# Square sums on GpSimd and a new order for the first block's attention in a feed-forward, attention, feed-forward layer

**Profile.** One profiled execution on the slowest core, in us unless ns is written; L12 is line 12 of the kernel. 1 busy time (PEld: TensorE's weight loads), 2 busy tenths in 40 slices (PEclk: granted clock), 3 DMA queues, 4 the chain that ended last, 5 costly groups with the idle time before them and its releaser, 6 DMA issues.

```text
span 4320.3 us, 84144 instructions; the slowest of 8 cores (4309.6 to 4320.3 us)
## 1 busy us (share of the span) xinstructions
PE 4176.7 (97%) x34982; PEld 3598.4 (83%) x34982; DVE 2406.4 (56%) x3029; ACT 1320.2 (31%) x2061; POOL 2.3 (0%) x17
## 2 busy tenths in 40 slices
PE   3789999999999999999999999999999999999999
PEld 2667788888888888888888888888888888888878
DVE  6767655455555555655556555555555556555462
ACT  3641333232232322333232232322333222232312
POOL 0000000000000000000000000000000000000000
PEclk9899999999999999999999999999999999999999
DMA  7510000000000000000000000000000000000000
GB/s 233 185 60 1 1 30 1 30 1 24 8 1 31 1 30 1 1 30 1 30 1 20 12 1 30 1 30 1 1 30 1 30 1 15 16 2 21 1 11 11
DMA packets 54794, 101.86 MB, mean 24 GB/s; under 512 B 1168, under 2 KB 50320, under 8 KB 51856
## 3 DMA queue, kind: packets, MB, share of 16 engines
q1 hardware_dynamic: 54416, 96.47, 7.0%
HBM read 79.69 MB, written 16.78 MB: 22 GB/s over the span
## 4 chain that ended last, share of the span: by engine, by line
PE 82%; issue 6%; DVE 5%; ACT 4%; DMA 2%; SPq 0%; DVEq 0%; ACTq 0%; another core or an unknown queue 0%
PE bank L1205 19%; PE bank L1206 19%; PE bank L1184 16%; PE bank L1185 16%; PE bank L1234 5%; PE bank L1262 5%; DVE g_l L410 2%; ACT g L950 1%; DMA up<-wupP 1%; PE bank L1152 1%; ACT g_h L954 1%; PE bank L1246 1%; ACT g L929 1%; ACT L950 1%; DMA dn<-wdnP 0%
## 5 line engine op out<-in xcount | busy, mean ns | idle before, releaser
L1184 PE MATMUL bank<-xn_h,w8u 128*128 128x256 bf16 x8192 | 1815.4, 274 | 40.6 <-ACT g_h L954 26.4
L1185 PE MATMUL bank<-xn_l,w8u 128*128 128x256 bf16 x8192 | 1815.1, 274 | 0.0
L1205 PE MATMUL bank<-g_h,w8d 128*128 128x256 bf16 x8192 | 1802.6, 273 | 12.0 <-DVE w8d L322 4.7
L1206 PE MATMUL bank<-g_l,w8d 128*128 128x256 bf16 x8192 | 1802.5, 273 | 0.0
L1184 PEld LDWEIGHTS bank<-xn_h,w8u 128*128 128x128 fp8e4 x8192 | 806.0, 98 | 147.5 <-issue 49.2
L1205 PEld LDWEIGHTS bank<-g_h,w8d 128*128 128x128 fp8e4 x8192 | 803.2, 98 | 114.5 <-issue 19.5
L1206 PEld LDWEIGHTS bank<-g_l,w8d 128*128 128x128 fp8e4 x8192 | 803.2, 98 | 112.2 <-issue 9.6
L1185 PEld LDWEIGHTS bank<-xn_l,w8u 128*128 128x128 fp8e4 x8192 | 805.9, 98 | 107.5 <-issue 0.7
L410 DVE TENSOR_TENSOR g_l<-g,g_h 128x512 bf16<-128x512 f32 x512 | 352.4, 688 | 626.6 <-ACT g_h L954 626.4
L421 DVE TENSOR_TENSOR acc<-acc,g 128x512 f32<-128x512 f32 x480 | 332.1, 692 | 425.0 <-ACT g L929 425.0
L929 ACT ACTIVATE g<-g 128x512 f32<-128x512 f32 x512 | 323.3, 631 | 702.8 <-DVE g_l L410 702.8
(11 more groups left out here) (169 smaller groups left out, 2008.3 us busy)
## 6 DMA issues: line engine op xcount, KB each, us to landing
dn<-wdnP SPq DMA_DIRECT2D x12, 2048.0 KB, 11.0
cb<-xT SPq DMA_DIRECT2D x16, 1024.0 KB, 9.5
up<-wupP SPq DMA_DIRECT2D x8, 2048.0 KB, 34.8
X<-xT SPq DMA_DIRECT2D x16, 1024.0 KB, 6.8
out<-X SPq DMA_DIRECT2D x15, 1024.0 KB, 5.1
gsT<-guidT SPq DMA_DIRECT2D x1, 2048.0 KB, 9.6
gd<-guid SPq DMA_DIRECT2D x1, 2048.0 KB, 10.1
out<-X SPq DMA_DIRECT2D x4, 256.0 KB, 2.2
```

What stands on the lines that cost most here:

```text
L1184: e.matmul(out, w, xn_h[:, t * B:(t + 1) * B], start=(t == 0), stop=False)
L1185: inst = e.matmul(out, w, xn_l[:, t * B:(t + 1) * B], start=False, stop=(t == DT - 1))
L1205: e.matmul(out, w, g_h[:, ft, :], start=(ft == 0), stop=False)
L1206: inst = e.matmul(out, w, g_l[:, ft, :], start=False, stop=(ft == FT - 1))
```

**Starting point.**

| what | value |
|---|---|
| time, median of 3 | 4319.94 us (lowest 4319.6) |
| profiled execution, its own time | 4321.88 us |
| its span, slowest core | 4320.3 us (cores 4309.6 to 4320.3) |
| TensorE matmul busy | 4176.7 us (97%) |
| VectorE busy | 2406.4 us (56%) |
| ScalarE busy | 1320.2 us (31%) |
| GpSimd busy | 2.3 us |

**Task.**

```python
def ternary_linear(x, w):
    alpha = mean(abs(w));  w_q = sign(w) * (abs(w) > 0.5 * alpha)
    rms = sqrt(sum(x * x, -1)) / sqrt(x.shape[-1])
    return (x / (rms + 1e-8)) @ w_q.T

def ffn(x):  return ternary_linear(gelu(ternary_linear(x, w_up)), w_down)

def attn(x):                       # window of the last 8 differences
    diffs = x[1:] - x[:-1];  mag = norm(diffs window);  normed = window / mag
    combined = pos_weights * tanh(2 * mag)   # 0.1 .. 1.0 over the window, fewer for the first 8 rows
    g = softmax(2 * cosine(normed, guidance))
    blended = 0.6 * normed + 0.4 * (g @ guidance)
    return sum(blended * combined) / max(sum(combined), 1e-8)

x = x + 0.5 * ffn(layernorm(x))
x = x + attn(layernorm(x))
x = x + 0.5 * ffn(layernorm(x))
```

**Change tried.** The addition of the squares (`ffn_add`) moves from VectorE to GpSimd with the same semaphores. GpSimd also fills `cmat`, an 8 by 8 table of weights, and the first eight rows of block 0 are made with one product and one reduction per feature tile. Pieces 4 to 7 of w_down are read again into buffers 0, 1, 3, 0. In feed-forward 0 and 1 the order on VectorE, ScalarE and TensorE changes; influence of block 0 and of the last block goes to banks M too, so its four quarters follow each other.

```diff
-            e.dma_start(out=dn[g - 4], in_=rows(wdn_hbm, g)).then_inc(s_wr[g], 16)
+            e.dma_start(out=dn[AGAIN[g]], in_=rows(wdn_hbm, g)).then_inc(s_wr[g], 16)
...
         for g in (6, 7):
-            e.wait_ge(s_td, g - 1)
-            e.dma_start(out=dn[g - 6], in_=rows(wdn_hbm, g)).then_inc(s_wr[g], 16)
+            e.wait_ge(s_td, g - 2)
+            e.dma_start(out=dn[AGAIN[g]], in_=rows(wdn_hbm, g)).then_inc(s_wr[g], 16)
...
# GpSimd
+        def ffn_add(f, p):
+
+            k = 16 * f + p
+            g = g32[p % 2]
+            e.wait_ge(s_gsqr, k + 1)
+            if p == 0:
+                wait(e, s_ssq, f)
+                e.tensor_copy(acc, g).then_inc(s_acc, 1)
+            else:
+                e.wait_ge(s_acc, k)
+                e.tensor_add(acc, acc, g).then_inc(s_acc, 1)
+
+        for f in range(2 * NB):
+            for p in range(NP):
+                ffn_add(f, p)
...
# VectorE, first eight rows
-            for p in range(1, 8):
-                for j in range(1, p + 1):
-                    c = 0.1 + 0.9 * (j - 1) / max(p - 1, 1)
-                    e.wait_ge(s_ie, n)
-                    e.scalar_tensor_tensor(u[:, :, p:p + 1], y[:, :, 7 + j:8 + j], 0.6 * c, u[:, :, p:p + 1],
-                                           ALU.mult, ALU.add).then_inc(s_ie, 1)
+            for t in range(DT):
+                prod = P[0][:, 64 * t:64 * t + 64].rearrange("q (p j) -> q p j", p=8)
+                step = e.scalar_tensor_tensor(prod, y[:, t, 7:15].unsqueeze(1).to_broadcast([128, 8, 8]), 0.6,
+                                              cmat.rearrange("q (p j) -> q p j", p=8), ALU.mult, ALU.mult)
...
+            for t in range(DT):
+                step = e.tensor_reduce(u[:, t, 0:8], P[0][:, 64 * t:64 * t + 64].rearrange("q (p j) -> q p j", p=8),
+                                       AX.X, ALU.add)
...
# VectorE, end of feed-forward 0
         ternary_down(1)
-        n1_var(1)
         ternary_down(2)
         ternary_down(3)
+        n1_var(1)
         ffn_scale(0)
+        ternary_down(4)
         ffn_out(0, 0, X[0], (s_res[0], 16))
+        ternary_down(5)
+        ffn_out(0, 1, X[0], None)
+        ternary_down(6)
+        ternary_down(7)
         n1_scale(1)
-        ternary_down(4)
-        ternary_down(5)
-        ternary_down(6)
-        ffn_out(0, 1, X[0], None)
-        ternary_down(7)
...
# VectorE, end of feed-forward 1
+        at_beta(0, 0)
+        at_beta(0, 1)
+        at_window(0, (4,))
         q_carry(0)
+        at_window(0, (5,))
         ffn_scale(1)
         at_window(0, (6, 7))
         ffn_out(1, 0, X[1], (s_res[1], 16))
         at_first_window()
         at_weights(0)
-        at_out(0, 0)
-        at_out(0, 1)
-        at_out(0, 2)
+        for q in range(NQ):
+            at_out(0, q)
         ffn_out(1, 1, X[1], None)
-        at_out(0, 3)
...
# ScalarE
-            if p == 12:
-                softmax_exp(0, 0)
-                softmax_exp(0, 1)
+        softmax_exp(0, 0)
+        softmax_exp(0, 1)
...
# TensorE, end of feed-forward 1
-        influence(0, 0)
-        influence(0, 1)
-        influence(0, 2)
+        for q in range(NQ):
+            influence(0, q)
         ffn_quarter(1, 1)
         ffn_quarter(1, 2, (0,))
-        influence(0, 3)
-        ffn_quarter(1, 2, (1,))
         n2_mean(0)
         n1_mean(2)
-        ffn_quarter(1, 3, (0,))
+        ffn_quarter(1, 2, (1,))
         n2_var(0)
-        ffn_quarter(1, 3, (1,))
+        ffn_quarter(1, 3)
+        n1_var(2)
```

More of the change, by code:

```diff
@@ L103, in build @@
     s8 = sb("s8", 8, F32)
+    cmat = sb("cmat", 64, F32)
     eps5 = sb("eps5", 1, F32)
@@ L117, in build @@
     dn = [sb(f"dn{i}", 4096, F32, at=UP_AT[u]) for i, u in enumerate(UNDER)]
+    AGAIN = {4: 0, 5: 1, 6: 3, 7: 0}
     SUMS = [4, 5, 0, 6, 1, 7, 2, 3]
@@ L124, in build @@
     M, O, ST, SIM, IB = bank[0:2], bank[2:4], bank[4], bank[5:7], bank[7]
+    CMAT = 35
     NC = 135
     def inf(b, q):
-        return (SIM[0], SIM[1], IB, SIM[0])[q] if b == 0 else (IB, SIM[0], SIM[1], IB)[q]
-    FIRST = 29
+        if b == 0:
+            return (SIM[0], SIM[1], M[0], M[1])[q]
+        return (IB, SIM[0], SIM[1], M[0] if b == NB - 1 else IB)[q]
+    FIRST = 2
     def sem(name):
         return nc.alloc_semaphore(name)
+    s_cmat = sem("first_weights_made")
     s_const, s_band = sem("constants_made"), sem("bands_masked")
@@ L215, in sync_prog @@
         for g in (6, 7):
-            e.wait_ge(s_td, g - 1)
-            e.dma_start(out=dn[g - 6], in_=rows(wdn_hbm, g)).then_inc(s_wr[g], 16)
-        e.wait_ge(s_td, 7)
+            e.wait_ge(s_td, g - 2)
+            e.dma_start(out=dn[AGAIN[g]], in_=rows(wdn_hbm, g)).then_inc(s_wr[g], 16)
+        e.wait_ge(s_td, 8)
         e.dma_start(out=gsT, in_=guidT_hbm.rearrange("(t p) g -> p t g", p=128)).then_inc(s_guidT, 16)
-        e.wait_ge(s_td, 8)
         e.wait_ge(s_gs, 2)
@@ L277, in gpsimd_prog @@
                         base=-1, channel_multiplier=1).then_inc(s_band, 1)
+        for p in range(8):
+            for j in range(1, p + 1):
+                e.memset(cmat[:, 8 * p + j:8 * p + j + 1], 0.1 + 0.9 * (j - 1) / max(p - 1, 1)).then_inc(s_cmat, 1)
+            if p < 7:
+                e.memset(cmat[:, 9 * p + (p > 0):8 * p + 9], 0.0).then_inc(s_cmat, 1)
+        def ffn_add(f, p):
[11 more added lines that the diff above has]
+                ffn_add(f, p)
     def vector_prog(e):
@@ L362, in ternary_down @@
             e.wait_ge(s_sd, t)
-            by_signs(dn[t if t < 4 else t % 2], w8d[:, t:t + 1, :], sgd[t % 3], s_td)
+            by_signs(dn[t if t < 4 else AGAIN[t]], w8d[:, t:t + 1, :], sgd[t % 3], s_td)
         UP_SUM = {0: 0, 1: 8, 3: 16, 4: 24, 6: 32, 7: 40}
@@ L410, in ffn_low @@
             e.tensor_sub(gl, pairs(g), gh).then_inc(s_lo, 1)
[L412 to L421, removed]
         def ffn_pair(f, p):
             ffn_low(f, p)
-            ffn_add(f, p)
         def ffn_scale(f):
@@ L611, in at_first_window @@
             e.wait_ge(s_u, 8)
-            e.memset(u[:, :, 0:8], 0.0).then_inc(s_ie, 1)
-            n = 1
-            for p in range(1, 8):
-                for j in range(1, p + 1):
-                    c = 0.1 + 0.9 * (j - 1) / max(p - 1, 1)
-                    e.wait_ge(s_ie, n)
-                    e.scalar_tensor_tensor(u[:, :, p:p + 1], y[:, :, 7 + j:8 + j], 0.6 * c, u[:, :, p:p + 1],
-                                           ALU.mult, ALU.add).then_inc(s_ie, 1)
-                    n += 1
-            return n
+            e.wait_ge(s_cmat, CMAT)
+            e.wait_ge(s_qt, 2)
+            for t in range(DT):
+                prod = P[0][:, 64 * t:64 * t + 64].rearrange("q (p j) -> q p j", p=8)
+                step = e.scalar_tensor_tensor(prod, y[:, t, 7:15].unsqueeze(1).to_broadcast([128, 8, 8]), 0.6,
+                                              cmat.rearrange("q (p j) -> q p j", p=8), ALU.mult, ALU.mult)
+            step.then_inc(s_ie, 1)
+            e.wait_ge(s_ie, 1)
+            for t in range(DT):
+                step = e.tensor_reduce(u[:, t, 0:8], P[0][:, 64 * t:64 * t + 64].rearrange("q (p j) -> q p j", p=8),
+                                       AX.X, ALU.add)
+            step.then_inc(s_ie, 1)
         NW = 10
         def at_weights(b):
-            n = b * NW + (29 if b else 0)
+            n = b * NW + (2 if b else 0)
             e.wait_ge(s_th2, 2 * b + 1)
@@ L642, in at_weights @@
                 e.wait_ge(s_iw, n)
[L643 to L651, removed]
+                e.wait_ge(s_cmat, CMAT)
+                e.wait_ge(s_qt, 2)
+                prod = P[1][:, 0:64].rearrange("q (p j) -> q p j", p=8)
+                e.tensor_mul(prod, t2w[:, 7:15].unsqueeze(1).to_broadcast([128, 8, 8]),
+                             cmat.rearrange("q (p j) -> q p j", p=8)).then_inc(s_iw, 1)
+                e.wait_ge(s_iw, n + 1)
+                e.tensor_reduce(iw[:, 0:8], prod, AX.X, ALU.add).then_inc(s_iw, 1)
+                n += 2
             e.wait_ge(s_iw, n)
@@ L657, in iw_done @@
         def iw_done(b):
-            return (b + 1) * NW + 29
+            return (b + 1) * NW + 2
         def q_carry(b):
@@ L736, in vector_prog @@
                 n1_centre(1)
-            ffn_add(0, p)
             if p % 2 == 0 and g == 3 or p % 2 and 4 <= g < 8:
@@ L777, in vector_prog @@
                 guidance_scale(1)
+                na_scale(0)
             if p == 5:
-                na_scale(0)
+                na_rows(0)
             if p == 6:
-                na_rows(0)
-            if p == 7:
                 na_steps(0)
@@ L787, in vector_prog @@
                 at_columns(0)
+            if p == 12:
                 at_max(0, 0)
                 at_max(0, 1)
-            if p == 12:
                 at_alpha(0)
@@ L793, in vector_prog @@
                 at_weighted(0)
-                at_beta(0, 0)
-                at_beta(0, 1)
             if p == 14:
@@ L799, in vector_prog @@
                 at_window(0, (2, 3))
```

(51 more changed lines are left out.)

**Predicted.** TensorE was taken to bound the kernel, so gains could come only from the first 540 us and the tail. Gains of 27 us, with 5 us set against them for GpSimd's additions, gave 4298 us, range 4278 to 4322 us.

**Effect.** The edit saved 1.3% of the run time.

The changed kernel takes 4266.16 us against 4319.94 us, a ratio of 0.9874 with a 95% interval of 0.986 to 0.9889: 54 us less. A program on all eight cores has executions in which one die (four of the cores) shows a lower granted clock, 0.83 against 1.00 in one of the changed kernel's; they are left out here, and of the profiled execution with the small steps back only cores 4 to 7 are read.

What follows compares the result with a forecast made beforehand.

Steps and rivals of the forecast that it cites:

- its 332 us: Steady part: 480 additions of 0.69 us leave VectorE, worth little because VectorE is not the limit there.
- a cost of 5 us: GpSimd's additions delay VectorE or the gelu buffers: 5 us set against the gain.
- a gain of about 1: Feed-forward 0: about 1 us gained.
- 27 us for it: Sum of the foreseen gains at the start and in the tail, before 5 us is set against it.
- The forecast slower way: Each feed-forward's last addition comes late; TensorE waits 1.5 us in each of 31, 46 us, giving 4344 us.
- 9 us foreseen: Start: down weights no longer behind block 0's residual; most of the 4.4 and 2.9 us waits and some clock go.
- the exponentials and clock: Feed-forward 1: exponentials leave the pair loop, 4 us of the 26.0 us wait for g_h, and 3 us of clock.
- 8 for the small steps: Block 0's second norm comes earlier: 4.1 us wait for xn_l goes, with 4 us of clock and early waits.
- its 3 and 4 us of clock and early waits: Early part: 3 us of clock with the exponentials' move, 4 us of clock and early waits with the small steps.
- 2 us foreseen: Tail of the kernel: 2 us gained.

Runs made afterwards that it cites:

- the small steps back: Changed kernel with block 0's first eight rows made by the old 56 small column steps: 4274.4 and 4275.5 us, and 4291.8 in the profiled execution.
- the down weights' part alone: Kernel before with only w_down pieces 4 to 7 read again into buffers 0, 1, 3, 0 and the new VectorE and ScalarE order: ratio 0.9968.

**Why the prediction was wrong.**

The prediction was 4298 us, 22 us less, with a range of 4278 to 4322 us; the kernel took 4266.16 us, 54 us less.

- **The main cause, and the step that failed.** The prediction said that the additions of the squares leave VectorE but that VectorE is not the limit in the steady part, so that its 332 us are worth little; it gave this move nothing but a cost of 5 us, and the pairs of feed-forward 0 a gain of about 1. That step failed. With the additions alone on GpSimd the kernel took 4288.1 to 4291.2 us, and the median span over the cores fell from 4314.0 to 4283.4 us, by 30.6 us: 8.4 in the pairs of feed-forward 0, 1.7 in feed-forward 1, 6.3 at the start of feed-forward 2 and 13.2 over the later blocks. With all of the change but this move (and ScalarE's old order, which alone changed nothing) it took 4285.0 to 4287.9 us and the median span was 34.1 us below that before, where the prediction had 27 us for it. Both together gave 54.0 us. So the move is worth 30.6 us in the kernel before and 19.9 on top of the rest, and either is more than the 7 us by which the rest was set too low.
- **How it came.** An engine that is 56% busy can hold others up through its order: the addition waited for ScalarE's square, up to 6.20 us under feed-forward 0, and what stood behind it on VectorE waited too. The page before had a sign of it, in the group of the additions: 332.1 us busy, with 425.0 us idle just before them, ended by the square. The move also takes the addition's own 0.69 us off VectorE, and no run separates the two.
- **The steady part.** About 13 us of TensorE's idle time from 540 to 4200 us was counted in the prediction and then held to be out of reach. It was a gain: 0.94 us a block, in two short waits, one for a sum over features on VectorE that stood behind an addition, and one for the last addition itself; the two make 12.2 of the 12.9 us gained over the 13 later blocks. With the additions put back on VectorE in the changed kernel those blocks took 3374.1 us instead of 3360.4.
- **The cost of GpSimd.** 5 us were set against the move. The additions took 1431 ns on the mean instead of 692, and did delay VectorE's split of the gelu from 688 to 799 ns, but this cost 2 us of time in feed-forward 1 (160.9 against 158.9 us with those 16 on VectorE), and none that shows in the later blocks. ScalarE's gelu waited for GpSimd's additions too, 8.4 us in six waits before the second threshold on core 0, which came 8.8 us earlier all the same. The forecast slower way was a late last addition in every feed-forward. TensorE waits for it once in the changed kernel, 2.9 us in feed-forward 1, where it waited 3.0 us for VectorE's before; from 540 to 4100 us no such wait is left.
- **The down weights.** That TensorE's waits for the residual (4.4 us) and for the later down weights (2.9 us) and some low clock go was right, and the size too large: 9 us foreseen, 5.2 measured, with the down weights' part alone as with the whole change.
- **Feed-forward 1 and the first rows.** 7 us were foreseen for the exponentials and clock, and 8 for the small steps. With the additions left on VectorE feed-forward 1 took 14.5 us less than before, close to the 15; with the whole change it was 12.7. TensorE's waits there for the high part of ScalarE's gelu fell from 6.8 us (core 7) to 1.6 (core 0), and stayed at 6.9 with the additions alone on GpSimd (core 5). With the small steps put back that stage took 169.1 instead of about 161 us, so their 8 us was sized right, though their 56 steps became 18 instructions and not about ten.
- **The start of feed-forward 2.** Another 8.7 us came here, for which the prediction had at most a part of its 3 and 4 us of clock and early waits. Before, TensorE waited 3.9 us there for ScalarE's gelu and then ran 10 us at a granted clock of 0.83. The additions alone take 6.3 us away, the rest of the change without them 6.5, both 8.7: the same waits go by either.
- **The end.** 2 us foreseen, 6.6 measured. TensorE's wait for the low part of the normed rows occurs twice in the whole trace, 4.1 us each, and only the first was looked at, as the waits had been read up to 540 us. The second is in the last block, in the waits before from 4160 to 4320 us. It is still 4.1 us with the additions alone on GpSimd, and gone with all of the change but them. The waits, and the window with the clock behind them:

```profile
PE bank L1184 <- DVE xn_l L394: 4.1, 1, 4.1
...
4190.00:4220.00 30.00, 25.94 (x214) 0.89 0.11 36
```

In the changed kernel the same stage has no such wait and the clock is 1.00:

```profile
4135.00:4165.00 30.00, 30.00 (x277) 1.00 0.11 36
```

The time lost there was the idle time and the lower clock that followed it: 4.1 us, and at most 0.11 of the window's 30 us, 3.3 us, an estimate; together that is enough for the 6.6 us measured.

**What to carry to other kernels.**

An operation that waits for another engine can cost its own engine more than its busy time: look in the page for a cheap group with a long idle time before it, and ask what stands behind it in that engine's order. Such an operation may go to an idle engine even where it runs twice as long, if its result has time. Read the waits over the whole span before a term is sized: two of 4 us at either end, or two of half a microsecond in each of 13 blocks, count as much as a long one. And two parts of a change can take the same wait away: here they gave 30.6 and 34.1 us by themselves, and 54.0 together.

**What the runs showed of the hardware.**

GpSimd's addition of 128x512 float32 took 1.27 us when VectorE was at rest, and up to 4.17 us beside it in the changed kernel. Timelines of GpSimd and VectorE there, core 0:

```profile
117.22 4.17 POOL L301 TENSOR_TENSOR acc<-acc,g 128x512 f32<-128x512 f32 x1 [1.90 <-ACT g L941]
```

```profile
115.79 4.47 DVE L350 SCALAR_TENSOR_TENSOR w8u<-up,thr,tern 128x4096 fp8e4<-128x4096 f32 x1
120.19 1.75 DVE L438 TENSOR_TENSOR g_l<-g,g_h 128x512 bf16<-128x512 f32 x1
```

The addition was issued at 117.22, ended at 121.39, and VectorE's operation ended at 120.26: 1.13 us remained, a little under an addition's own time. The split that followed on VectorE took 1.75 us instead of 0.69. So the two didn't slow each other gradually; each waited for the other's instruction to end. It repeats: on that core the 16 additions issued inside the attention norm's `ln<-ln,sB` took 2.39 to 2.41 us and ended 1.12 to 1.13 us after it, while the 15 issued inside `ln<-X,bank`, which has one of its inputs in PSUM, took 1.27 or 1.28. The Trainium skill ("SBUF — State Buffer", "Who interferes with whom") says that a VectorE instruction with two inputs in SBUF contends with a GpSimd instruction that reads SBUF, one with at most one input there does not, and the ports they share are an exclusive lock; the trace agrees. The Trainium skill also gives an addition of 2048 elements on GpSimd as about twice as long as on VectorE ("GPSIMD Engine Reference", side-by-side cycle accounting); with 512 elements the pages of the two profiles have 1431 against 692 ns, 2.07 times.

The cores of one execution don't go through the start alike: the pairs of feed-forward 0 took 92.0 to 95.6 us in one execution of the kernel before. On the core with 92.0 ScalarE waited 2.4 us for loads of w_down there, and on that with 95.6 it waited 5.3. A difference of 2 us there says nothing.
